# A three-layer attention over 39 fields: new engine orders, whole transposes of the probabilities, one batch of means, filler products

**Trace summary.** The page is one execution under the profiler, slowest core; times in us unless marked ns, Lnnn a source line. Parts: engine busy times, 40 slices in busy tenths (PEclk is TensorE's granted clock), DMA queues, the critical chain, the costliest instruction groups (busy, mean ns, idle before and its releaser), DMA issues.

```text
span 267.4 us, 12443 instructions; the slowest of 8 cores (261.4 to 267.4 us)
## 1 busy us (share of the span) xinstructions
PE 231.8 (87%) x5457; PEld 182.4 (68%) x5457; DVE 210.8 (79%) x432; ACT 176.3 (66%) x398; POOL 134.9 (50%) x166
## 2 busy tenths in 40 slices
PE   5785879999999999999999999999999999877431
PEld 5653657787777777777777777778778678656321
DVE  3513456799999999999999999999999988893561
ACT  0024348878778778878868878877877877864320
POOL 4775416459448458458458457467467232022030
PEclk9999999999999999999999999999999999997655
DMA  3010000000000000000000000000000000000000
GB/s 73 16 22 12 4 12 13 13 13 10 10 13 10 10 10 13 12 12 13 10 10 13 10 10 14 10 10 15 11 10 13 6 2 5 2 2 2 0 5 0
DMA packets 3100, 3.06 MB, mean 11 GB/s; under 512 B 1918, under 2 KB 2060, under 8 KB 3046
## 3 DMA queue, kind: packets, MB, share of 16 engines
q0 software_dynamic: 2112, 1.77, 3.6%
q1 hardware_dynamic: 686, 0.28, 0.7%
q10 hardware_dynamic: 248, 0.20, 0.3%
HBM read 2.24 MB, written 0.00 MB: 8 GB/s over the span
## 4 chain that ended last, share of the span: by engine, by line
PE 50%; DVE 37%; ACT 4%; issue 4%; DMA 2%; POOL 0%; DVEq 0%; ACTq 0%
PE ps_ty L456 11%; PE ps_s L437 10%; PE ps_key L391 10%; DVE probs L753 8%; DVE partial L779 8%; DVE top L746 8%; PE ps_ty L425 7%; PE ps_val L402 5%; DVE probs L739 4%; DVE den L727 4%; ACT mix L670 3%; DVE inv L733 2%; PE ps_ty L447 2%; PE ps_x L378 2%; DVE partial_skip L761 1%
## 5 line engine op out<-in xcount | busy, mean ns | idle before, releaser
L670 ACT ACTIVATE mix<-ps_ty,same 117x312 f32<-117x312 f32 (+1 forms) x132 | 58.5, 516 | 26.8 <-PE ps_ty L425 26.8
L247 POOL DMA_INDIRECT tok_main<-in_tables,row_main x44 | 52.4, 1191 | 43.5 <-PE ps_val L402 33.8
L391 PE MATMUL ps_key<-x,key_w 64*64 64x234 f32 (+1 forms) x528 | 67.8, 368 | 0.9 <-ACT x L631 0.9
L746 DVE TENSOR_REDUCE top<-ps_s 103x12 f32<-103x468 f32 (+1 forms) x66 | 42.1, 638 | 20.9 <-PE ps_s L437 19.1
L631 ACT ACTIVATE keys<-ps_key 128x468 f32<-128x468 f32 (+1 forms) x66 | 37.4, 567 | 26.9 <-PE ps_key L391 26.9
L727 DVE TENSOR_REDUCE den<-probs 103x12 f32<-103x468 f32 (+1 forms) x66 | 41.8, 633 | 12.9 <-ACT probs L679 9.2
L456 PE MATMUL ps_ty<-mix,vals 117*64 117x117 f32 x688 | 45.8, 274 | 4.8 <-ACT mix L670 4.5
L425 PEld LDWEIGHTS ps_ty<-ident,probs 39*64 39x64 f32 (+1 forms) x1376 | 31.4, 132 | 23.0 <-issue 22.2
L391 PEld LDWEIGHTS ps_key<-x,key_w 64*64 64x64 f32 x528 | 42.6, 139 | 6.3 <-issue 1.4
L456 PEld LDWEIGHTS ps_ty<-mix,vals 117*64 117x64 f32 x688 | 36.1, 138 | 15.6 <-issue 14.5
L425 PE MATMUL ps_ty<-ident,probs 39*64 39x39 f32 (+1 forms) x1376 | 35.4, 224 | 12.8 <-DVE probs L739 10.8
(11 more groups left out here) (86 smaller groups left out, 233.7 us busy)
## 6 DMA issues: line engine op xcount, KB each, us to landing
tok_main<-in_tables,row_main POOLq DMA_INDIRECT x44
tok_rest<-in_tables,row_rest POOLq DMA_INDIRECT x22
key_in<-in_w_key ACTq DMA_DIRECT2D x1, 144.0 KB, 2.8
val_in<-in_w_val SPq DMA_DIRECT2D x1, 144.0 KB, 4.0
res_w<-in_wres_t SPq DMA_DIRECT2D x2, 32.0 KB
num_in<-in_num ACTq DMA_DIRECT2D x1, 52.4 KB
fin_in<-in_w_fin SPq DMA_DIRECT2D x1, 41.8 KB
cat_sb<-in_cat SPq DMA_DIRECT2D x1, 27.1 KB
```

What stands on the lines that cost most here:

```text
L247: pool.indirect_dma_start(out=tok_main[:, c, t, :], out_offset=None, in_=tab_rows, in_offset=bass.IndirectOffsetOnAxis(ap=row_main[:, c, t ...
L391: last = nc.tensor.matmul(ps_key[half, h * G * TOK:h * G * TOK + groups_in(c) * TOK], key_w[half, n, h, :], tokens_of(n, c)[half], start=T ...
L670: last = nc.scalar.activation(mix[n][:, :, j, 0:groups_in(c), :].rearrange("p n g q -> p g n q"), ps_ty[0:TOK, 0:groups_in(c), TURNED:TURN ...
L746: nc.vector.tensor_reduce(top[n][0:rows].rearrange("p t h j -> p t (h j)"), ps_s[0:rows, :, 0:J * H * F].rearrange("p t (r k) -> p t r k", ...
```

**Timings so far.**

- time, median of 3 runs: 271.3 us (269.31 to 273.31)
- span of the profiled execution: 267.4 us on the slowest core (261.4 to 267.4)
- TensorE busy: 231.8 us (87%), 5457 instructions
- VectorE busy: 210.8 us (79%), 432
- ScalarE busy: 176.3 us (66%), 398
- GpSimd busy: 134.9 us (50%), 166
- chain that ended last: TensorE 50%, VectorE 37%, ScalarE 4%, issue 4%

**Computes.**

```python
num_emb = num_features[:, :, None] * W_num[None] + b_num[None]      # 13 fields
cat_emb = cat_tables[jnp.arange(26), cat_features]                  # 26 fields
x = jnp.concatenate([num_emb, cat_emb], axis=1)                     # (2048, 39, 64)
for l in range(3):                                                  # two heads of 32
    Q, K, V = x @ wq.T, x @ wk.T, x @ wv.T                          # per head
    attn = softmax(einsum('bqhd,bkhd->bhqk', Q, K) / sqrt(32))
    x = einsum('bhqk,bkhd->bqhd', attn, V).reshape(b, f, e) @ wo.T + x @ wres.T
return sigmoid(x.reshape(b, -1) @ W_final.T + b_final)
```

**Change tried.**

- TensorE turns the probabilities of a chunk with four whole transposes (104 rows, both groups at once) into a bank of their own, where it made 16 products per group, each of 39 rows and part of the columns.
- `x`, `keys`, `vals`, `probs`, `mix`, `worth`, `gain`, `skip` get 2 or 4 buffers, and the skip sums a PSUM bank of their own.
- All chunks are full, the last too.
- The odd layers keep the two samples on swapped halves of the partitions; a skip product stands between the key products of the two heads.
- Each engine has a new order and new lags; a chunk's work begins in turn 0 and layer 0 is two turns later.
- The reciprocal and the product of the last layer are made in two batches (20 chunks, 2 chunks) in place of one each chunk; the addition of the heads is left to the final products.
- GpSimd no longer waits for TensorE's values between gathers.
- Ahead of the loop: some memsets are moved behind the index copy, the table of the exponential is loaded early, the numbers of chunk 1 are made before the loop.
- `keep_busy` makes 4 products that nobody reads ahead of the loop, 3 and 6 in the last turns, and 16 behind the loop.

```diff
-        x = [sb(f"x{n}", [P, 2, G, TOK]) for n in range(L)]
-        keys = [sb(f"keys{n}", [P, G, J, H, F]) for n in range(L)]
+        x = [sb(f"x{n}", [P, 4, G, TOK]) for n in range(L)]
+        keys = [sb(f"keys{n}", [P, 2, G, J, H, F]) for n in range(L)]
...
+        num_all, den_all, inv_all = [sb(name, [QROWS, CHUNKS, T, H, J]) for name in ("num_all", "den_all", "inv_all")]
+        mean_all = sb("mean_all", [QROWS, T, H, CHUNKS, J])
...
+        def half_of(n, t):
+            side = (t + n) % 2
+            return slice(E * side, E * (side + 1))
...
                 for i in range(CHUNKS + 10):
...
+                    for k in at(i, 3):
+                        gather_next(k, 1)
+                    for c in at(i, 10):
+                        multiply_worth(c)
+                    for k in at(i, 0):
+                        gather_next(k, 2)
+                    for c in at(i, 8):
+                        multiply_skip(c)
+                    for k in at(i, 2):
+                        gather_next(k, 0)
...
                 def turn_probs(n, c):
+                    pe.wait_ge(p_ready[n], c + 1)
+                    wait(*held["turned"])
                     for t in range(T):
                         for h in range(H):
-                            k = TURNED + (t * H + h) * F
-                            for g in range(groups_in(c)):
-                                rows = slice(HALF * g, HALF * g + F)
-                                for first, end in TILES:
-                                    last = nc.tensor.matmul(ps_ty[first:end, g, k:k + F],
-                                                            probs[n][0][rows, t, h, :, :].rearrange("p j k -> p (j k)")[:, first:end],
-                                                            ident[rows, rows], start=(g == 0), stop=True, skip_group_check=True)
+                            k = (t * H + h) * P
+                            last = nc.tensor.transpose(ps_t[0:TOK, k:k + TURN_ROWS],
+                                                       probs[n][:, c % 2, t, h, :, :].rearrange("p j k -> p (j k)"),
+                                                       ident[0:TURN_ROWS, 0:TURN_ROWS])
...
+                def keep_busy(count):
+                    for _ in range(count):
+                        nc.tensor.matmul(ps_x[:, 0:P], ident[:], ident[:], start=True, stop=True, skip_group_check=True)
...
+                for i in range(CHUNKS + 4):
+                    for c in at(i, 2):
+                        score(0, c)
+                    project(i, keys=(1, 3), skip=(1, 4))
+                    for c in at(i, 2):
+                        project_values(0, c)
+                    for c in at(i, 4):
+                        if c == CHUNKS - 1:
+                            keep_busy(3)
+                        mix_values(1, c)
+                    for c in at(i, 3):
+                        score(1, c)
+                        project_values(1, c)
+                    project(i, keys=(2, 4), skip=(0, 2))
+                    for c in at(i, 0):
+                        turn_tokens(c)
+                    for c in at(i, 2):
+                        turn_probs(0, c)
+                    for c in at(i, 4):
+                        score(2, c)
+                    project(i, keys=(0, 1))
+                    for c in at(i, 4):
+                        project_worth(c)
+                    for c in at(i, 2):
+                        mix_values(0, c)
+                    for c in at(i, 3):
+                        if c == CHUNKS - 1:
+                            pe.wait_ge(x_ready[0], CHUNKS)
+                            keep_busy(6)
+                        turn_probs(1, c)
+                keep_busy(16)
...
+                for i in range(CHUNKS + 4):
+                    for c in at(i, 0):
+                        maxima(0, c)
+                        subtract(0, c)
+                        sums(0, c)
+                        invert(0, c)
+                    for c in at(i, 1):
+                        maxima(1, c)
+                    for c in at(i, 0):
+                        probabilities(0, c)
+                    for c in at(i, 1):
+                        subtract(1, c)
+                    for c in at(i, 4):
+                        skip_logits(c)
+                    for c in at(i, 3):
+                        sums(2, c)
+                    for c in at(i, 1):
+                        sums(1, c)
+                        invert(1, c)
+                    for c in at(i, 2):
+                        maxima(2, c)
+                    for c in at(i, 1):
+                        probabilities(1, c)
+                    for c in at(i, 2):
+                        subtract(2, c)
+                    for c in at(i, 4):
+                        head_logits(c)
+                    if i == FEW - 1 + 4:
+                        head_means(0, FEW, 1)
+                head_means(FEW, CHUNKS, 2)
```

More of the change, by code:

```diff
@@ L49, with at @@
 ZROWS = CHUNKS * J
-AHEAD, PAST = 3, 4
-STEPS = range(-AHEAD, CHUNKS + PAST)
 def groups_in(c):
     return min(G, GROUPS - c * G)
-def rows_in(c):
-    return HALF * (groups_in(c) - 1) + F
+def at(i, lag):
+    return [i - lag] if 0 <= i - lag < CHUNKS else []
 def recsys_attention(nc, num, cat, tables, w_key, w_val, wres_t, w_fin, b_fin, out):
@@ new lines, in recsys_attention @@
+        vals = [sb(f"vals{n}", [TOK, 2, T, G, H, E]) for n in range(L - 1)]
+        probs = [sb(f"probs{n}", [TURN_ROWS, 2 if n < L - 1 else 4, T, H, J, F]) for n in range(L)]
+        top = [sb(f"top{n}", [QROWS, T, H, J]) for n in range(L)]
+        den = [sb(f"den{n}", [QROWS, T, H, J]) for n in range(L - 1)]
+        inv = [sb(f"inv{n}", [QROWS, T, H, J]) for n in range(L - 1)]
+        mix = [sb(f"mix{n}", [TOK, 2, T * H, J, G, F]) for n in range(L - 1)]
+        worth = sb("worth", [QROWS, 2, T, H, J, F])
@@ L206, in recsys_attention @@
         MAIN_IDX_MADE = 4
-        def chunks_at(i):
-            return [i - lag if 0 <= i - lag < CHUNKS else None for lag in range(-AHEAD, PAST + 1)]
+        FEW = CHUNKS - 2
         def tokens_of(n, c):
-            return x[n][:, c % 2, 0:groups_in(c)].rearrange("p g x -> p (g x)")
+            return x[n][:, c % 4].rearrange("p g x -> p (g x)")
+        def half_of(n, t):
+            side = (t + n) % 2
+            return slice(E * side, E * (side + 1))
         def probs_of(n, c):
-            return probs[n][c % len(probs[n])]
+            return probs[n][0:QROWS, c % (2 if n < last_l else 4)]
         def token_cols(c):
@@ L258, in gather_rest, with gather_next @@
                     ).then_inc(rest_in[m % 2], 16)
[L260 to L270, removed]
-                        else:
-                            gather_main(2 * m + 1, k - 1)
+                def gather_next(k, part):
+                    if k < 2:
+                        return
+                    if k % 2 == 0:
+                        if part < 2:
+                            gather_main(k, part)
+                        else:
+                            gather_rest(k // 2, 0)
+                    elif part == 0:
+                        gather_rest(k // 2, 1)
+                    else:
+                        gather_main(k, part - 1)
                 def multiply_numbers(c):
@@ L340, in _ @@
                     gather_main(1, t)
[L342 to L358, removed]
+                multiply_numbers(1)
+                add_bias(1)
+                for i in range(CHUNKS + 10):
+                    for c in at(i, 4):
+                        if c > 1:
+                            add_bias(c)
+                    for k in at(i, 3):
[9 more added lines that the diff above has]
+                    for c in at(i, 3):
+                        if c > 1:
+                            multiply_numbers(c)
                 for k in range(4):
@@ L381, in turn @@
                                             tok_rest[:, m].rearrange("p t e -> p (t e)"), ident[0:WIDE, 0:WIDE])
-                    rows = ng * NUM_ROWS
-                    nc.tensor.transpose(x[:, 0:ng, CAT_ROWS:TOK], tok_num[0:rows, c % 2].rearrange("p t e -> p (t e)"),
+                    rows = G * NUM_ROWS
+                    nc.tensor.transpose(x[:, :, CAT_ROWS:TOK], tok_num[0:rows, c % 2].rearrange("p t e -> p (t e)"),
                                         ident[0:rows, 0:rows]).then_inc(x_turned, 1)
-                def project_keys(n, c):
-                    for h in range(H):
-                        for t in range(T):
[L390 to L394, removed]
@@ L396, in project_values, with keys_of_head @@
-                def project_values(n, c):
-                    for g in range(groups_in(c)):
-                        for t in range(T):
-                            half = slice(E * t, E * (t + 1))
+                def keys_of_head(n, c, h):
+                    if h == 0:
+                        pe.wait_ge(x_ready[n], c + 1)
+                        wait(*held["keys"])
```

(156 more changed lines are left out.)

291 lines of the change are left out of this document (56 added, 235 removed).

**Forecast.** The prediction took VectorE and TensorE to set the loop's pace together, TensorE alone after the change. 271.3 - 20 (loop) - 2 (head) - 2 (drain) = 247 us, in a range of 236 to 257 us.

**Outcome.** The kernel now needs 5.5% less time.

The kernel after takes 255.05 us (254.72 to 255.37), the kernel before 271.06 us: a ratio of 0.9453, 95% interval 0.9422 to 0.9484, 16.0 us less.

The account below looks back on a forecast made before the run.

Parts of the forecast that it names:

- VectorE and TensorE set the pace together: Steady loop: VectorE busy 47.0 and TensorE 47.9 of 50 us; VectorE's 9.4 us a chunk become about 7.8.
- the way to a slower kernel: VectorE's hidden wait moves into a long instruction and transposes cost 0.9 us a chunk more: about 285 us; slower 0.02.
- Whole transposes take 0.8 us a chunk off TensorE: Loop: 8 whole transposes replace 64 records a chunk; pace 10.1 to about 9.2 us, 20 us over 22 chunks.
- The new order may help: Loop: double buffers and the new order should keep VectorE and TensorE from waiting for each other; nothing booked.
- The head gives 2 us: Ahead of the loop: 1.28 us on ScalarE goes behind the gathers, some memsets leave the index path: 2 us.
- The drain gives 2 us: Drain: filler products and fewer small sums give 3 us; the full last chunk takes 1 us back.

Follow-up runs that it names:

- both edits: Kernel before, with four whole transposes and the last layer's reciprocal, product and addition made in two batches: 276.01 us, 1.0212 of the kernel before.

**Why the prediction was right, and where it was wrong.**

The forecast was 247 us, in 236 to 257 us; 255.05 us was measured. The direction and the range held. The loop gained what I had forecast, 20.3 us against 20 us, but not for the reason that I gave, so that the match is luck; the head and the drain lost 6.5 us where I had booked 4 us of gain. The pace below is the time of one chunk in the steady loop.

**The main cause: TensorE's products got cheaper beside their new neighbours.** On cores whose semaphores come in time, the loop took 10.1 us a chunk before and 8.75 us after; on the slowest core it took 9.25 us after, and with 22 chunks that is most of the 16.0 us gained. The steps between are runs:

| kernel | pace, us | step |
|---|---|---|
| before | 10.1 | |
| before, last layer's small operations in batches | 9.7 | -0.4 |
| the same, and whole transposes | 10.05 | +0.35 |
| after, with each sample on the same half in all layers | 9.35 | -0.7 |
| after | 8.75 | -0.6 |

The last step is one line, and worth 6.2 us of time (261.29 against 255.05 us); on the slowest cores, whose semaphores come late, it is 0.3 us a chunk (9.55 against 9.25 us). With swapped halves a skip product reads one half of the partitions and writes the other, while the key products beside it stay on the same half in and out: they use different quarters of the array, and keys, skip and keys take 0.80 us where they took 1.19 us one after another. This agrees with the Trainium skill, TensorEngine Tiling (Array Packing), § Tiling Modes, where the 64x64 mode has four tiles that work independently.

The step of 0.7 us holds the new order, the lags, the double buffers and GpSimd's freed gathers together, and no run takes them apart. Waits can be little of it: in the kernel before with batches and whole transposes TensorE was busy 49.26 of 50 us, so waiting cost at most 0.74 / 50 x 10.05 = 0.15 us a chunk. The chain shows the products themselves shorter beside the key products: layer 0's values 0.44 us where it gave them 0.59 us, the worth products 0.40 us against 0.54 us. What the chain gives to TensorE's products in one chunk, mean of ten, in the kernel before with both edits (core 5) and in the kernel after with each sample on the same half (core 0):

| us a chunk | before, with both edits | after, same halves |
|---|---|---|
| keys | 2.37 | 2.26 |
| skip products | 0.98 | 0.79 |
| values and worth | 1.73 | 1.39 |
| turning the probabilities | 1.21 | 1.02 |
| scores | 1.37 | 1.66 |
| mixing | 1.91 | 1.91 |
| turning the tokens | 0.35 | 0.35 |
| nothing that the profile shows | 0.13 | 0 |

These are all the pieces of the chain there: it never leaves TensorE. So the step of 0.7 us is again cheaper products, though no run says which edit made each cheaper.

**"VectorE and TensorE set the pace together; without its small operations VectorE leaves it to TensorE."** Right. With these operations in batches alone the kernel took 266.35 us and every core 9.7 us a chunk. In the kernel after VectorE's busy time is 7.6 us a chunk on core 0 (43.17 of 50 us), near the 7.8 us of the forecast; before it was 9.5 us (47.03 of 50 us), where the forecast wrote 9.4 us. The addition of six columns took 1.41 us before, and 0.17 us in the drain. In the loop of the kernel before it stands beside GpSimd's product:

```profile
104.75 1.41 DVE L779 TENSOR_TENSOR partial<-part_h 103x6 f32<-103x6 f32 x1
...
104.94 1.18 POOL L307 TENSOR_TENSOR gain<-probs,worth 103x468 f32<-103x468 f32 x1
```

With the gathers behind chunk 3 left out of the kernel after, a division of VectorE was stretched from 0.63 to 1.53 us in the same way, beside the same product. So the way to a slower kernel that I had named, VectorE's hidden wait in a long instruction, came true in that run; in the kernel after it is rare (its divisions take 0.68 us on average from 100 to 200 us on core 5). The Trainium skill, SBUF — State Buffer, § SBUF: two separate sides, says that VectorE with two SBUF inputs and GpSimd take one pair of ports in turn, each for a whole instruction, and the one that starts first has them. Both traces agree in that VectorE's instruction ends only when GpSimd's is over (at 106.16 and 106.12 us, and at 123.41 and 122.91 us). They differ on who comes first: in the kernel before VectorE's record begins 0.19 us ahead of GpSimd's, and VectorE still waits.

**"Whole transposes take 0.8 us a chunk off TensorE."** Wrong, and in sign. Alone in the kernel before they made it slower, 275.23 us: 10.4 us a chunk on the four cores with late semaphores (below), and 10.05 us, for 10.1 us before, on the others; beside the batches they cost 0.35 us a chunk on cores whose semaphores come in time. I had set 1.6 us of busy time a chunk against 0.4 us for each four transposes, 0.8 us for the eight. But that busy time was a union that overlapped with the neighbours' products: in the chain the small ones (16 products a chunk and layer, and so 8 a group, not 16) take about 1.0 us a chunk, and the eight whole ones 1.21 us. In the kernel after the eight take 1.02 us of the chain: four of them stand behind the transposes of the tokens and take 0.43 us, the other four stand behind the mixing and take 0.58 us. A page of the Trainium skill, TensorEngine Tiling (Array Packing), § Key Properties, says that a change of the tiling mode drains the array. The longer products behind the transposes (0.59 against 0.50 us) and the shorter transposes behind other transposes agree with it, but no run isolates the change of mode, and the lost overlap with small products would lengthen the products behind them as well. The sum did not add up either: 9.7 us of TensorE's work less 0.8 us is 8.9 us a chunk, and I wrote 9.2 us.

**"The new order may help, but I book nothing for it."** This left out the largest term: 0.7 and 0.6 us a chunk, of which 0.6 us are the swapped halves. The diff showed both the swapped halves and the skip product between the heads' keys. The forecast pace of 9.2 us was met on the slowest cores by two errors that cancel: 0.45 us of gain that I missed, and 0.45 us of late semaphores.

**Late semaphores.** A semaphore is the counter by which one engine tells another that a piece is done. On cores 4 to 7 of the kernel after some of TensorE's products tell of their end late, the same ones in nearly every chunk. The timelines of TensorE and ScalarE on core 5, then core 0, in the kernel after:

```profile
126.56 0.36 PE L388 MATMUL ps_key<-x,key_w 64*64 64x234 f32 x2
...
127.64 0.57 ACT L597 ACTIVATE keys<-ps_key 128x468 f32<-128x468 f32 x1 [0.55 <-PE ps_key L388]
```

```profile
127.84 0.38 PE L388 MATMUL ps_key<-x,key_w 64*64 64x234 f32 x2
...
128.27 0.57 ACT L597 ACTIVATE keys<-ps_key 128x468 f32<-128x468 f32 x1
```

On core 0 ScalarE starts 0.05 us after the last key product, on core 5 it idles and starts 0.72 us after it. In the trace's records of semaphores, the layer-1 skip product's comes 1.28 us after its start on core 5 and 0.43 us on core 0. With the gathers behind chunk 3 left out, no core has one late in the loop. The kernel after shows the same within one execution: on core 5 this semaphore comes 1.0 to 1.3 us after the product's start from 51 to 191 us, and 0.4 us after it from 201 us on; the last gather is issued at 190.76 us. The next two chunks then take 8.7 us each on core 5 too. This explains 9.2 against 8.75 us. It is shown that it goes with the gathers, not how.

**"The head gives 2 us."** Wrong: the first maxima came 4.8 us later. On cores 4 to 7 the first scores' semaphore was late, and most so on cores 5 and 7: on core 5 TensorE began the scores at 18.68 us and VectorE's maxima started at 24.23 us, where they started at 19.7 to 20.0 us on cores 0 to 3. A second wait lies behind it on all cores: TensorE turns chunk 2's rows ahead of chunk 0's probabilities, and its last gather was issued at 23.04 us on core 0, behind three of later chunks. With chunk 2's gathers first the kernel took 254.16 us; cores 0 to 3 ended 2.2 to 3.3 us earlier on the mean of four executions, the slowest core hardly.

**"The drain gives 2 us."** Wrong: from the last maxima to the end it took 1.7 us more. The last layer's reciprocal of 20 chunks stands behind the last maxima in VectorE's order:

```profile
241.88 0.55 DVE num_all L716
242.43 1.57 DVE inv_all L725
...
244.10 0.41 DVE mean_all L728
```

That is 2.0 us in the chain. TensorE's granted clock did rise, to 0.84 on average from 240 us to the end, where it was 0.50 from 250 to 260 us before, but VectorE leads there. The filler products of the last turns stand in the chain themselves:

```profile
233.14 1.53 PE ps_x L495 x12
...
235.78 0.86 PE ps_x L495 x6
```

That is 2.4 us ahead of the last maxima, and so within the 216.4 us of the middle stretch. No run leaves them out, so it stays open what they cost and what the higher clock gave back.

**What to carry to other kernels.**

Where TensorE is busy all the time, price a block of small products by what the chain gives to it and to its neighbours, not by its busy time. In these traces small products ran beside other small ones, and transposes of full height in their place gave nothing. When a product can be laid on the quarters that its neighbour leaves free, it may cost nearly nothing. Taking work off one engine moves the others in time, so look at which instructions of VectorE and GpSimd will then meet.

**What the runs showed of the hardware.**

- A small instruction can be long for another engine's sake: VectorE's addition of six columns took 1.41 us beside GpSimd's product and 0.17 us without it.
- TensorE's semaphores came up to 0.9 us late in the loop of the kernel after (and up to 1.2 us with whole transposes in the kernel before), on one set of four cores in each kernel that gathers there. They were on time again once the gathers had ended. It cost nothing in the loop of the kernel before (10.1 us a chunk on all cores) and with batches alone (9.7 us on all cores), 0.35 us a chunk with whole transposes in the kernel before, 0.2 us in the kernel after without the swap and 0.45 us in the kernel after. Once, ahead of the loop, it was about 4.5 us (the first maxima at 24.2 us on core 5 and at 19.7 us on core 0).
- Which four cores these are did not go with the kernel. On the chip of the runs with whole transposes and with batches they were cores 0 to 3; the kernel after without the later gathers ran there too, and had its first maxima at 20.9 to 23.7 us on cores 0 to 3 against 19.6 to 19.9 us on cores 4 to 7. On the chip of the runs without the swap and with chunk 2's gathers first they were cores 4 to 7; there the kernel before too ended later on cores 4 to 7 (263.4 to 268.8 us against 261.4 to 265.1 us). Whether the chip or something else in these two series decides stays open.
